# Inverting softmax denominators through 32x32 transposes, and moving buffers and weight loads of an eight-core transformer layer

**Profiler page.** The page is one execution under the profiler, slowest core; times in us unless marked ns, Lnnn a source line. Parts: engine busy times, 40 slices in busy tenths (PEclk is TensorE's granted clock), DMA queues, the critical chain, the costliest instruction groups (busy, mean ns, idle before and its releaser), DMA issues.

```text
span 3016.5 us, 42420 instructions; the slowest of 8 cores (3006.6 to 3016.5 us)
## 1 busy us (share of the span) xinstructions
PE 2784.2 (92%) x13652; PEld 1192.0 (40%) x13652; DVE 1458.1 (48%) x2343; ACT 1297.8 (43%) x1330; POOL 126.0 (4%) x244
## 2 busy tenths in 40 slices
PE   3799999997698989898999999999999997999999
PEld 2344444442233434343333334334444454544444
DVE  6121122115888788877877786773222233312121
ACT  5200010113587888898888888992000022100000
POOL 0000000000000000000000000101001000011000
PEclk8899999998999999999999999999999998999999
DMA  8656666655112113030203010606876769496842
GB/s 255 111 107 117 112 112 116 110 98 100 25 19 38 31 27 57 1 57 1 57 1 57 2 28 1 112 1 131 180 165 139 164 173 214 127 179 139 160 117 70
DMA packets 77028, 279.94 MB, mean 93 GB/s; under 512 B 8848, under 2 KB 9104, under 8 KB 62864
## 3 DMA queue, kind: packets, MB, share of 16 engines
q0 software_dynamic: 33616, 176.24, 33.6%
q1 hardware_dynamic: 38592, 84.20, 9.4%
q10 hardware_dynamic: 4608, 16.78, 1.9%
HBM read 417.76 MB, written 33.55 MB: 150 GB/s over the span
## 4 chain that ended last, share of the span: by engine, by line
PE 60%; DVE 17%; ACT 9%; DMA 7%; issue 6%; DVEq 1%; ACTq 0%; SPq 0%; POOLq 0%
PE big L581 25%; PE big L416 14%; ACT uring L677 8%; PE big L494 6%; DVE sinv L906 5%; PE bank L508 5%; DVE tsum L871 3%; DMA xres<-xown 2%; DMA x2q<-x2scr 2%; DVE tsum L867 2%; PE big L392 2%; PE bank L394 2%; PE bank L355 2%; DVE red L879 1%; DVE sq L781 1%
## 5 line engine op out<-in xcount | busy, mean ns | idle before, releaser
L677 ACT ACTIVATE uring<-big,shift 128x1024 bf16<-128x1024 f32 (+1 forms) x1056 | 1115.2, 1100 | 206.4 <-PE big L494 164.2
L494 PE MATMUL big<-qr,KV 128*128 128x512 bf16 x2080 | 629.8, 383 | 37.9 <-ACT uring L677 30.7
L508 PE MATMUL bank<-uring,KV 128*128 128x512 bf16 x2080 | 628.3, 383 | 17.3 <-DVE qr L913 16.6
L581 PE MATMUL big<-xnT,qr 128*128 128x512 bf16 x2816 | 616.7, 379 | 1.2 <-DVE xsum L1016 1.2
L416 PE MATMUL big<-xnT,wq 128*128 128x512 bf16 x2048 | 456.7, 382 | 27.1 <-DMA wq<-wqh 16.3
L581 PEld LDWEIGHTS big<-xnT,qr 128*128 128x128 bf16 x2816 | 275.1, 98 | 331.2 <-issue 2.5
L1016 DVE TENSOR_TENSOR xsum<-big,xres 128x512 f32<-128x512 f32 x128 | 88.5, 692 | 525.5 <-DMA xres<-xown 188.8
L494 PEld LDWEIGHTS big<-qr,KV 128*128 128x128 bf16 x2080 | 173.5, 98 | 381.7 <-issue 289.1
L508 PEld LDWEIGHTS bank<-uring,KV 128*128 128x128 bf16 x2080 | 202.7, 98 | 272.3 <-issue 33.1
L416 PEld LDWEIGHTS big<-xnT,wq 128*128 128x128 bf16 x2048 | 198.1, 98 | 277.5 <-issue 52.0
L581 PE MATMUL big<-KV,qr 128*128 128x512 bf16 x1280 | 280.5, 379 | 0.0
(11 more groups left out here) (123 smaller groups left out, 1707.8 us busy)
## 6 DMA issues: line engine op xcount, KB each, us to landing
wq<-wqh POOLq DMA_DIRECT2D x32, 1024.0 KB, 8.8
xnT<-xt POOLq DMA_DIRECT2D x32, 1024.0 KB, 8.5
xnT<-woh POOLq DMA_DIRECT2D x48, 512.0 KB, 22.5
xnT<-wbh POOLq DMA_DIRECT2D x40, 512.0 KB, 25.6
qr<-xt POOLq DMA_DIRECT2D x16, 1024.0 KB, 8.7
xe<-xt POOLq DMA_DIRECT2D x16, 1024.0 KB, 8.8
xres<-xown SPq DMA_DIRECT2D x64, 256.0 KB, 7.9
x2scr<-xsum SPq DMA_DIRECT2D x64, 256.0 KB, 7.8
```

Of the source, the lines that this page charges most:

```text
L494: ins = t.matmul(to, key_tile(j), qr[:, 4096 + e * 512:4096 + (e + 1) * 512], start=True, stop=(j != e))
L508: ins = t.matmul(ppv[e % 2], value_tile(j), u_t(b, 1, i), start=(j == 0), stop=(j == e))
L581: ins = t.matmul(yps[n % NB], raw3[:, tt, c * 128:(c + 1) * 128], ws[s % 3][:, c * 512:(c + 1) * 512], start=(c == 0), stop=(c == 31 and s ...
L677: s.activation(u_t(b, len(tiles)), big[b % 2][:, 0:n], AF.Exp, bias=shift[:], scale=SCALE).then_inc(a_exp, 1)
```

**Timings so far.**

| what | before |
|---|---|
| time, median of 3 runs | 3020.01 us (3016.03 to 3063.62) |
| profiled execution | 3018.03 us, span of its slowest core 3016.5 us |
| TensorE (PE) busy | 2784.2 us, 92% |
| VectorE (DVE) busy | 1458.1 us, 48% |
| ScalarE (ACT) busy | 1297.8 us, 43% |
| attention (700 to 2060 us): PE, DVE, ACT busy | 1226.9, 1071.0, 1134.8 of 1360 us |
| VectorE, the multiplication of a block by its inverse (line 913, 128x512) | 64 times 0.69 us |
| VectorE, masked first addition of a block (lines 860 and 862, 61 each) | 45.7 and 25.5 us |
| chain that ended last | PE 60%, DVE 17%, ACT 9%, DMA 7%, issue 6% |

**Computes.**

```python
x = x + attn(layernorm(x))          # x: 1 x 8192 x 4096
x = x + ffn(layernorm(x))

# attn: 32 heads of 128, one shared key/value head
q = (x @ wq).reshape(B, T, 32, 128); k = x @ wk; v = x @ wv
scores = einsum('bqhd,bkd->bhqk', q, k) / sqrt(128), causal
out = einsum('bhqk,bkd->bqhd', softmax(scores), v) @ wo
# ffn: base linear layer, and 8 LoRA experts of rank 16, top 2 by a router
w = normalised top-2 of softmax(x @ W_router.T)
x @ W_base.T + b_base + 2 * einsum(x @ lora_A, lora_B, w)
```

**Patch.** Four things are done together:

- The inverse: `den` is transposed in blocks of 32x32, one column of each of the 16 blocks is inverted (16 values per partition), and a second transpose spreads them out again. It takes one or two ticks in place of four.
- The mask of the padded keys is added to the scores by a second mask matmul on key tile 0, in place of a multiplication on VectorE.
- In the start, the four buffers of own rows lie where the queries come later, one buffer of the normalised rows moves, the second query weight waits for row block 5, the keys' weights and the first early quarter are loaded behind row block 7, and the early quarters begin three halves sooner.
- Slices 8, 9 and 10 (before: 8 and 9) go by token halves; the 32 quarters of the second normalisation go into units 54 to 75 (before: two in each of units 56 to 71), and the bias has three buffers.

```diff
-         + [(s, tt) for half in (LOW, HIGH) for s in (8, 9) for tt in half]
-         + [(s, tt) for s in range(10, 16) for tt in range(8)])
+         + [(s, tt) for half in (LOW, HIGH) for s in (8, 9, 10) for tt in half]
+         + [(s, tt) for s in range(11, 16) for tt in range(8)])
-NORM_UNIT = UNIT_OF[(6, 4)]
+QUARTER_UNIT = [UNIT_OF[(7, 3)] - 1 + (10 * k) // 16 for k in range(16)] + [
+    UNIT_OF[(8, 0)] + (3 * k) // 4 for k in range(16)]
...
-                d = max(d, inv[e - 1][3] + (3 if e >= 12 else 1))
+                d = max(d, inv[e - 1][0] + (3 if e >= 12 else 1))
-            inv.append([d + q for q in range(4)] if e >= 12 else [d] * 4)
+            inv.append((d, d + 1) if e >= 12 else (d, d))
-EARLY_QUARTER = {5 + (7 * j) // 4: j for j in range(4 * NEARLY)}
+EARLY_QUARTER = {2 + (29 * j) // 16: j for j in range(4 * NEARLY)}
...
-        xst = [p.bitcast(F32) for p in (qr[:, 20480:28672], qr[:, 28672:36864], KV[:, 0:8192],
-                                        KV[:, 8192:16384])]
-        xnb = [qr[:, 0:4096], xe1[:]]
+        xst = [qr[:, 4096 + i * 8192:12288 + i * 8192].bitcast(F32) for i in range(4)]
+        xnb = [kwork[:, 0:4096], xe1[:]]
...
+                        masks = [m for m, on in ((padneg, j == 0), (diagneg, j == e)) if on]
                         ins = t.matmul(to, key_tile(j), qr[:, 4096 + e * 512:4096 + (e + 1) * 512],
-                                       start=True, stop=(j != e))
-                        if j == e:
-                            ins = t.matmul(to, ident[:], diagneg[:], start=False, stop=True)
+                                       start=True, stop=not masks)
+                        for m in masks:
+                            ins = t.matmul(to, ident[:], m[:], start=False, stop=m is masks[-1])
...
-                    if pairs >= 2 and first:
-                        v.scalar_tensor_tensor(tsum[:, 0:512], u_t(b0, 1), nopad[:], u_t(b0 + 1, 1),
-                                               OP.mult, OP.add).then_inc(d_t, 1)
-                        v.tensor_tensor(tsum[:, 512:1024], u_t(b0, 1, 1), u_t(b0 + 1, 1, 1),
-                                        OP.add).then_inc(d_t, 1)
...
-                    v.reciprocal(sinv[:, q * 128:(q + 1) * 128],
-                                 den[:, q * 128:(q + 1) * 128]).then_inc(d_rec, 1)
+                    v.transpose(sinv[:], den).then_inc(d_rec, 1)
+                    v.wait_ge(d_rec, e + 1)
+                    v.reciprocal(inv16[:].unsqueeze(2),
+                                 sinv[:].rearrange("p (b j) -> p b j", b=16)[:, :, 0:1]).then_inc(d_ri, 1)
...
+                    v.transpose(sinv[:].rearrange("p (b j) -> p b j", b=16),
+                                inv16[:].unsqueeze(2).to_broadcast([128, 16, 32])).then_inc(d_rb, 1)
...
                 g.wait_ge(c_xo[3], 16)
                 load_wq(0)
+                g.wait_ge(c_xo[1], 32)
                 load_wq(1)
-                g.wait_ge(a_ap, 8)
+                g.wait_ge(c_xo[3], 32)
                 load_kv_weights()
+                load_early(0)
                 g.wait_ge(p_tx, 32)
-                load_early(0)
                 load_early(1)
```

More of the change, by code:

```diff
@@ L32 @@
          + [(s, tt) for half in (LOW, HIGH) for s in (6, 7) for tt in half]
-         + [(s, tt) for half in (LOW, HIGH) for s in (8, 9) for tt in half]
-         + [(s, tt) for s in range(10, 16) for tt in range(8)])
+         + [(s, tt) for half in (LOW, HIGH) for s in (8, 9, 10) for tt in half]
+         + [(s, tt) for s in range(11, 16) for tt in range(8)])
 UNIT_OF = {u: n for n, u in enumerate(UNITS)}
 FINAL_UNIT = [max(n for n, u in enumerate(UNITS) if u[0] == s) for s in range(16)]
-NORM_UNIT = UNIT_OF[(6, 4)]
+QUARTER_UNIT = [UNIT_OF[(7, 3)] - 1 + (10 * k) // 16 for k in range(16)] + [
+    UNIT_OF[(8, 0)] + (3 * k) // 4 for k in range(16)]
+QUARTERS_AT = {n: [k for k in range(32) if QUARTER_UNIT[k] == n] for n in QUARTER_UNIT}
+ROUTER_AT = {QUARTER_UNIT[4 * tt + 3] + 1: tt for tt in range(8)}
+EXPERT_AT = {QUARTER_UNIT[4 * tt + 3] + 2: tt for tt in range(8)}
 def n_batches(e):
@@ L79, in sum_ticks @@
             if k == SUMS_BY[e] and e >= 1:
-                d = max(d, inv[e - 1][3] + (3 if e >= 12 else 1))
+                d = max(d, inv[e - 1][0] + (3 if e >= 12 else 1))
             den.append(d)
         if b1 == FIRST_BATCH[e + 1]:
-            inv.append([d + q for q in range(4)] if e >= 12 else [d] * 4)
-            assert e + 2 >= NENT or inv[e][3] <= FIRST_BATCH[e + 2] + 1
+            inv.append((d, d + 1) if e >= 12 else (d, d))
+            assert e + 2 >= NENT or inv[e][1] <= FIRST_BATCH[e + 2] + 1
     return add, den, inv
@@ L132, in build_nc @@
     diag_in = nc.dram_tensor("diagc", [128, 512], BF16, kind="ExternalInput").ap()
-    pad_in = nc.dram_tensor("padc", [128, 1], F32, kind="ExternalInput").ap()
+    pad_in = nc.dram_tensor("padc", [128, 512], BF16, kind="ExternalInput").ap()
     sel_in = nc.dram_tensor("selc", [128, 256], F32, kind="ExternalInput").ap()
@@ L147, in build_nc @@
         ident = left(held, "identsb", [128, 128], BF16)
-        diagneg = left(held, "diagneg", [128, 512], BF16)
-        nopad = left(held, "nopad", [128, 1], F32)
+        masks = left(held, "masks", [128, 1024], BF16)
+        diagneg, padneg = masks[:, 0:512], masks[:, 512:1024]
         ones = left(held, "ones", [128, 128], BF16)
@@ L167, in build_nc @@
         pk = contextlib.ExitStack()
[L168 to L171, removed]
+        kwork = right(pk, "kwork", [128, 5120], BF16)
+        sq = kwork[:, 0:2048]
+        kA, kB, kC = (kwork[:, 2048 + i * 1024:3072 + i * 1024].bitcast(F32) for i in range(3))
         sel = right(pk, "selsb", [128, 256], F32)
@@ L184, in build_nc @@
         sinv = right(p3, "sinv", [128, 512], F32)
+        inv16 = right(p3, "inv16", [128, 16], F32)
         p3.close()
@@ L192, in build_nc @@
         xn2q = [right(p4, f"xn2q{i}", [128, 1024], BF16) for i in range(2)]
-        biasb = [right(p4, f"biasb{i}", [128, 512], F32) for i in range(2)]
+        biasb = [right(p4, f"biasb{i}", [128, 512], F32) for i in range(2)] + [masks[:].bitcast(F32)]
         wra = right(p4, "wrasb", [128, NCHUNK * 136], BF16)
@@ L293, in build_nc @@
                 sem(n) for n in ("p_k", "d_kr", "d_k", "p_v", "d_vr", "d_v", "p_vt", "a_vt"))
-            p_sc, a_exp, p_pv, d_t, d_red, d_sum, p_den, d_rec, d_raw = (
-                sem(n) for n in ("p_sc", "a_exp", "p_pv", "d_t", "d_red", "d_sum", "p_den", "d_rec", "d_raw"))
+            p_sc, a_exp, p_pv, d_t, d_red, d_sum, p_den, d_rec, d_ri, d_rb, d_raw = (
+                sem(n) for n in ("p_sc", "a_exp", "p_pv", "d_t", "d_red", "d_sum", "p_den", "d_rec", "d_ri", "d_rb", "d_raw"))
             c_w = [sem(f"c_w{i}") for i in range(3)]
@@ L300, in build_nc @@
             c_wra, c_lb = sem("c_wra"), sem("c_lb")
-            c_bias = [sem(f"c_bias{i}") for i in range(2)]
+            c_bias = [sem(f"c_bias{i}") for i in range(3)]
             p_y, d_y, d_bs, d_xb = sem("p_y"), sem("d_y"), sem("d_bs"), sem("d_xb")
@@ L516, in denominators @@
                     if k == SUMS_BY[e] and e >= 1:
-                        t.wait_ge(d_rec, 4 * e)
+                        t.wait_ge(d_rec, e)
                     if k == 0:
@@ L566, in pe @@
                 for n, (s, tt) in enumerate(UNITS):
[L567 to L574, removed]
+                    for k in QUARTERS_AT.get(n, ()):
+                        quarter(k)
+                    if n in ROUTER_AT:
+                        router(ROUTER_AT[n])
+                    if n in EXPERT_AT:
+                        expert_transpose(EXPERT_AT[n])
                     t.wait_ge(c_w[s % 3], 128 * (s // 3 + 1))
@@ L849, in add_group @@
                     to = red[i % NRED]
[L851 to L854, removed]
+                    if pairs == 0:
                         v.tensor_copy(to[:], u_t(b0, 1)).then_inc(d_red, 1)
-                    if pairs == 0:
                         add_to_sum(i)
                         return
-                    if pairs >= 2 and first:
-                        v.scalar_tensor_tensor(tsum[:, 0:512], u_t(b0, 1), nopad[:], u_t(b0 + 1, 1),
-                                               OP.mult, OP.add).then_inc(d_t, 1)
-                        v.tensor_tensor(tsum[:, 512:1024], u_t(b0, 1, 1), u_t(b0 + 1, 1, 1),
-                                        OP.add).then_inc(d_t, 1)
-                        n += 2
-                        v.wait_ge(d_t, n)
-                    elif pairs >= 2:
+                    if pairs >= 2:
                         v.tensor_tensor(tsum[:], u_t(b0, 2), u_t(b0 + 1, 2), OP.add).then_inc(d_t, 1)
@@ L874, in add_group @@
                     x = tsum[:] if pairs >= 2 else u_t(b0, 2)
-                    if pairs == 1 and first:
-                        ins = v.scalar_tensor_tensor(to[:], x[:, 0:512], nopad[:], x[:, 512:1024],
-                                                     OP.mult, OP.add)
```

(62 more changed lines are left out.)

**Estimate beforehand.** TensorE, busy for 92% of the span, was taken to set the end, so time could come only from its idle stretches: 3,020 - 20 (start) - 42 (attention) - 10 (normalisation) = about 2,948 us, range 2,915 to 2,985.

**After the run.** Run time went down by 2.7%.

The changed kernel takes 2937.96 us (median of 5 runs) against 3018.26 us: a ratio of 0.9731, 95% interval 0.9719 to 0.9744, or 80 us less.

The account below looks back on a forecast made before the run.

Parts of the forecast that it names:

- attention term: Attention: some 60 us of TensorE's waits on VectorE go, against 18 us of added mask matmuls; net 42 us off.
- The cost of a block: Attention, inverse per block of queries: 1.6 us of VectorE in place of 3.7 us.
- 163 us had been counted: VectorE's work in the attention: 135 us less for the inverse, some 28 us less without the masked additions.
- 93 us of waits that end on VectorE: Attention: TensorE's waits on VectorE, 28.6 + 21.4 + 16.6 us and 27 us in smaller rows; some 60 us expected to go.
- 64 more mask matmuls: Attention, on TensorE: at most 25 us by the existing ones, counted as 18 us against the gain.
- Part of the waits turning into waits for ScalarE: Attention: part of the remaining VectorE waits becomes waits for ScalarE's exponentials, 1,117 us of work that remain; no size given.
- 20 us off the start: Start: earlier loads and two early quarters of matmuls cover TensorE's 22.5 us stand for the third query weight; 20 us off.
- The rows that were said to land last: Start: the last rows were said to land at 65.5 us, behind a 27.4 us transfer.
- 10 us off the normalisation among the slices: Second normalisation: spreading 32 quarters over 22 units in place of 16 eases 23.2 us of waits; 10 us off.
- The third slice that is needed earlier: Normalisation stretch: a third slice needed earlier, where transfers are full, counts against the easing; no separate size given.
- The strongest way to the other side: Attention and slices: costly transposes leave the chain unshortened, extra matmuls cost in full, early slice stalls TensorE; about 3,025 us.

Follow-up runs that it names:

- long inverse: Changed kernel with two reciprocals of 160 columns replacing the one of 16; ratio to before 1.0212 in two ticks, 0.9936 over the old four ticks.

**Why the prediction was nearly right, and where its attention term was mis-sized.**

The main cause of the 80 us is VectorE's time for inverting the denominators of a block: 3.68 us in four reciprocals of 128 columns became 1.68 us in two transposes and a reciprocal of 16 columns, and TensorE waited less in the attention (the stage from the first score to the first weight slice). With all else as in the change and the old inverse put back, the attention took 1330.6 us in place of 1288.7 us and the time rose by 46 us. On an equal plan the effect is larger still: with the inverse's steps at four places in VectorE's order, as before the change, the short inverse has the attention at 1270.9 us, the old one at 1330.6 us, a difference of 59.7 us. The attention's 54.5 us on core 2 come apart as 12.6 us for the mask and what else changed there (1343.2 to 1330.6 us), 59.7 us for the short inverse, less 17.8 us that its new plan, with the steps at two places, gives back.

Point by point, against 2,948 us predicted and 2,938 us measured:

- *The attention bound by TensorE's waits for VectorE, not by VectorE's work; 60 us of waits to go, less 18 us for matmuls, 42 us net.* The mechanism held, the size did not: 54.5 us on core 2, 50 to 56 us by core. The cost of a block was well estimated (1.6 us against 1.68 us); VectorE's work fell by 132 us where 163 us had been counted. Of 93 us of waits that end on VectorE, 44 us went (22.5 + 13.9 + 5.2 + 3.7 + 2.2 + 1.3 = 49 us are left; these are the slowest cores, on core 0 it is 95 to 47 us). By that alone the term would have been too large. Two things that the sum had wrong or left out made up for it.
- *64 more mask matmuls, counted as 18 us against the gain.* This is the term that was mis-sized. With the mask put back on VectorE, and so without these matmuls, TensorE was busy for 7.9 us less in the attention (core 0) and idle for 14.1 us more, and the kernel was 10 us slower. The matmuls cost some 8 us, and moving the mask was a gain with them counted.
- *Nothing was said of TensorE's clock.* With the old inverse put back, the same 5,580 matmuls of the attention took 1,220.2 us in place of 1,207.1 us (core 0): of the 41.9 us that came back, 28.8 us are idle time and 13.1 us are slower matmuls. In the first 100 us of the attention, where the blocks are short, TensorE was busy for 70 us with the old inverse at a granted clock of 0.81, a mean between the two levels, 1.2 and 2.4 GHz, and for 77 us at 0.97 with the short one; in the kernel before it was 66 us and 0.83. So the longer waits came with slower matmuls around them. Much of the gain lies in these first blocks. In the first 200 us ScalarE did 125 operations before, 150 after and 128 with the old inverse; at the 1.2 us per operation of the stretches behind (163 to 174 in 200 us) 25 operations are an estimated 30 us.
- *Part of the waits turning into waits for ScalarE.* They did not: 30.7 us before, 31.4 us after.
- *20 us off the start.* It was 15 to 21 us by core. The prediction took the 22.5 us of the third query weight's transfer for TensorE's wait; the wait was 16.3 us on that core. It went, and the mechanism held: the keys' weights and the first early quarter now move behind the rows, and the transfers' share from 60 to 90 us rose from 0.53 to 0.89 (core 2). With the old load order put back the first score came 12.4 us later, and TensorE waited 5.3 us for the keys' weights and 4.4 us for the first early quarter. The rows that were said to land last, at 65.5 us, were the last block but one. On core 2 VectorE's statistics of that block began at 59.8 us in place of 64.0 us, and those of the last block at 71.1 us in place of 70.8 us, so the rows as a whole were not there sooner.
- *10 us off the normalisation among the slices.* TensorE's waits for the quarters fell from between 15.0 and 23.2 us, by core, to between 8.6 and 12.9 us; the slices' stage as a whole took 5 to 13 us less. The third slice that is needed earlier shows no wait of its own. The new order of the slices was not tried alone, and in the experiments, which all have it, this stage took 941 to 965 us by core, against 956 to 962 us before and 945 to 955 us in the change. So the 10 us are not shown to be the order's.
- *The strongest way to the other side: a transpose of 32-bit words as costly as two old reciprocals.* It took 0.71 us, less than one of them (0.92 us).

The range of 2,915 to 2,985 us held the time, and faster by over 2% was the likeliest of the three. That the sum came within 10 us is in part luck: the waits that were to go were put some 12 to 16 us too high, the mask's matmuls some 10 us too high, and some 13 us of faster matmuls were left out.

That the gain is VectorE's time per block, whatever the plan, is not the whole of it. Nearly the same VectorE time as before (3.73 us per block), put on the new plan with its two places, had the attention at 1424.1 us, far above the 1343.2 us of before; spread over the old four places it was 1344.2 us. So it counts where VectorE's time lies in the order, as well as how long it is in all. The new plan does two things, it puts the steps close together and draws the next block's first sum forward; which of the two costs the 80 us with the long inverse, and the 17.8 us with the short one, was not told apart.

**What to carry to other kernels.**

Where a matrix engine runs in a fixed order and waits for the results of a helper that is 80% busy, as VectorE was in the attention, do not go by the helper's busy share alone. Look at how long it is away at a stretch from the next result that is waited for: the same 3.7 us per block was worth 80 us more or less by its place in the order. When a task becomes shorter, first change it in its old places and time that, and only then tighten the plan around it: here the old plan with the short task was the fastest of all (0.9679 against 0.9731). When a matmul has put the same row into all partitions, a 32x32 transpose turns the equal rows of each block into equal columns, so only one column of each block has to be inverted, and a second transpose spreads it again: two passes (1.42 us) and a short reciprocal (0.25 us) in place of 3.68 us.

**What the runs showed of the hardware that was not expected.**

- A reciprocal on VectorE cost several times as much per column as other operations: 0.253 us for 16 columns, 0.921 us for 128 and 1.153 us for 160, which is 6.0 ns per column between the first two and 7.3 ns between the last two; a transpose of 512 columns took 0.711 us, 1.4 ns per column, and a multiplication of that size 0.692 us.
- The Trainium skill, "VectorE: DVE Perf Modes", section "Walkthrough: the 8-slice pipeline in each mode", says that the reciprocal is an iterative division with a repeat count of 8. The rows above agree in kind, though not by a factor of 8: 0.921 us for 128 columns is 7.2 ns per column, some five times the time per column of the other two operations.
- The Trainium skill, "Vector Engine (DVE) Microarchitecture Reference", section 3.8, says that the 32x32 transpose is pipelined to sustain one element per cycle per lane. The rows agree: it took 0.711 us where an elementwise operation of the same shape took 0.692 us, reading from PSUM as well as reading one column of SBUF 32 times.
